# Moving the queries, scores and maxima of a second attention into the first FFN, and reordering what is left of it

**Trace summary.** How to read it: one execution, slowest core, us unless ns; L and a number is a source line. 1 busy time by engine, 2 the same in 40 slices (tenths; PEclk the granted TensorE clock), 3 DMA queues, 4 the chain that set the end, 5 groups by cost and what they waited for, 6 DMA issues and landing times. The chain is left out here.

```text
span 1237.7 us, 21602 instructions
## 1 busy us (share of the span) xinstructions
PE 1046.8 (85%) x7584; PEld 717.8 (58%) x7584; DVE 909.9 (74%) x2214; ACT 615.0 (50%) x1407; POOL 377.7 (31%) x661
## 2 busy tenths in 40 slices
PE   3768999999999999785799999999565866878877
PEld 1457788878888788663465666655333333444443
DVE  4578999999999988876556566666577576777875
ACT  2357777877777787774343332332343433122131
POOL 1736474647464745421000001003335331000000
PEclk9689999999999999987899999999766566988897
DMA  7235856565656584667400001100000000000000
GB/s 254 85 78 116 188 116 137 103 137 102 139 100 134 98 147 89 137 157 134 147 1 1 1 10 10 18 1 5 5 18 6 9 5 9 1 18 1 18 18 17
DMA packets 207211, 85.64 MB, mean 69 GB/s; under 512 B 166016, under 2 KB 199936, under 8 KB 206336
## 3 DMA queue, kind: packets, MB, share of 16 engines
q1 hardware_dynamic: 204656, 76.92, 29.5%
q10 hardware_dynamic: 2448, 7.35, 2.1%
HBM read 20.80 MB, written 2.10 MB: 18 GB/s over the span
## 5 line engine op out<-in xcount | busy, mean ns | idle before, releaser
L551 ACT ACTIVATE pk<-p,einvp 128x192 f16<-128x192 f32 (+1 forms) x256 | 109.1, 496 | 74.2 <-DVE einvp L949 74.2
L1830 PE MATMUL bV<-raw,va 128*128 128x256 f16 x832 | 106.7, 282 | 17.0 <-DMA raw<-pk 9.6
L686 ACT ACTIVATE e<-pS 128x512 f32<-128x512 f32 x64 | 38.1, 596 | 158.9 <-PE pS L285 158.9
L1275 DVE SCALAR_TENSOR_TENSOR e<-pP,e 128x512 f32<-128x512 f32 x64 | 44.1, 691 | 97.4 <-PE pP L285 91.5
L1632 POOL TENSOR_TENSOR qh<-qa,qh 128x512 f16<-128x512 f32 x64 | 74.1, 1158 | 132.0 <-ACT qh L523 131.9
L970 DVE SCALAR_TENSOR_TENSOR pk<-p,einvp,pk 128x192 f16<-128x192 f32 (+1 forms) x256 | 106.7, 478 | 10.4 <-ACT pk L551 8.8
L1830 PEld LDWEIGHTS bV<-raw,va 128*128 128x128 f16 x832 | 83.4, 101 | 31.0 <-DMA raw<-pk 10.1
L283 PE MATMUL bQ<-xT,parts 128*128 128x256 f16 x244 | 69.1, 283 | 20.7 <-DVE rv L923 12.5
L1636 POOL TENSOR_TENSOR qa<-qa,qs 128x512 f32<-128x512 f32 x64 | 81.2, 1270 | 0.3
L1814 PEld LDWEIGHTS bQ<-hsel,sq 128*128 128x128 f32 x488 | 62.6, 196 | 25.6 <-DVE qs L941 22.0
L786 ACT ACTIVATE e<-pS 128x512 f32<-128x512 f32 x40 | 23.8, 594 | 103.8 <-PE pS L285 103.7
(11 more groups left out here) (463 smaller groups left out, 3413.7 us busy)
## 6 DMA issues: line engine op xcount, KB each, us to landing
raw<-qh SPq DMA_DIRECT2D x256, 64.0 KB, 2.1
va<-va SPq DMA_DIRECT2D x40, 128.0 KB, 2.9
va<-vC SPq DMA_DIRECT2D x24, 128.0 KB, 3.1
raw<-in_w_q SPq DMA_DIRECT2D x2, 1024.0 KB, 13.8
raw<-in_w_kv SPq DMA_DIRECT2D x2, 1024.0 KB, 13.8
raw<-in_w_o SPq DMA_DIRECT2D x1, 2048.0 KB, 7.9
raw<-in_w_g ACTq DMA_DIRECT2D x1, 2048.0 KB, 9.7
raw<-in_w_u ACTq DMA_DIRECT2D x1, 2048.0 KB, 8.6
```

Source lines behind the costliest of these rows:

```text
L551: last = act.activation(pk[:, n % 2, hh, HI_AT[t]:HI_AT[t] + SPAN[t]], p[:, n % 2, hh, AT[t]:AT[t] + SPAN[t]], ACT.Copy, scale=einvp[:, n ...
L1275: dve.scalar_tensor_tensor(out=hh32[:, u % 2, :], in0=[bPa, bPb][u % 2][:, :], scalar=HS / WS, in1=sg[:, u % 2, :], op0=ALU.mult, op1=ALU. ...
L1830: last = pe.matmul(bV[:, t * 2 * P:(t + 1) * 2 * P], va[:, b % 2, of, cols], pT[:, r, :, turned, :], start=(k == 0), stop=(k == len(terms) ...
```

**Timings so far.**

| what | value |
|---|---|
| time, median of 3 | 1239.45 us (1236.9 to 1239.69) |
| profiled execution, its time | 1239.57 us |
| its span in the trace | 1237.7 us |
| busy: TensorE / VectorE / ScalarE / GpSimd | 1046.8 / 909.9 / 615.0 / 377.7 us |
| one batch of attention 1 on the chain of waits | 20.4 us |
| VectorE: one maximum (128x512), one low part of queries (128x512) | 0.68 / 0.68 us |
| ScalarE: one exponential (128x512), one high part (128x512) | 0.68 / 0.62 us |
| GpSimd: one low part of exponentials (128x512) | 1.16 us |
| last busy TensorE of FFN 0, first products of FFN 1 | about 870 us, about 1050 us |

**Reference program.**

```python
# layer 1 attention: 16 heads of 16, 64 context keys for each batch
q = _qdq(x) @ _qdq(wq).T + bq           # _qdq: int8 quantise and dequantise by row
kv = cond @ wkv.T + bkv
k, v = jnp.split(kv, 2, axis=-1)
attn = softmax(einsum('bnhd,bmhd->bhnm', q, k) * scale)
o = einsum('bhnm,bmhd->bnhd', attn, v).reshape(B, N, C)
out = _qdq(o) @ _qdq(wp).T + bp
# FFN of layer 0 (E = 2 experts, 1024 wide)
g = einsum('td,efd->etf', x, w_gate); u = einsum('td,efd->etf', x, w_up)
y = einsum('etf,edf->etd', silu(g) * u, w_down)
out = einsum('etd,te->td', y, onehot * top_w)
```

**Patch.** Queries, plain scores, maxima and their split of batches 0 to 5 are made inside FFN 0, in units 8 to 13 of groups 1 to 3; those of batches 6 and 7 in slots 1 to 5 of the attention loop. Queries are computed from dequantised float16 pairs (three products and a bias product) rather than from integers and a spread scale, so scale products, their copies and the multiplications by them go. Maxima are transposed by DMA. The queries of all batches have a place of their own, the turned scores have four PSUM banks rather than two, and exponentials two sets of buffers. In slot s TensorE makes all turned scores of batch s+1 and then PV of batch s; the output product lags by two slots and has twice the products. Norm, transposes and router logits of the first group of FFN 1 lie in the last slots. In groups 1 and 2 of FFN 0 the transposes of the next group's tokens go from unit 8 to unit 15.

```diff
+        q1T = flat[:, 0:4096].bitcast(F16).rearrange("p (b j k n) -> p b j k n", b=B, j=2, k=KC)
+        mxT = flat[:, 4096:5120].bitcast(BF16).rearrange("p (b t n) -> p b t n", b=B, t=NT)
+        xi = flat[:, 5120:6144].bitcast(F16).rearrange("p (b j n) -> p b j n", b=2, j=2)
+        kbh = flat[:, 6144:7168].bitcast(F16).rearrange("p (r k h n) -> p r k h n", r=2, k=KC, h=HC)
+        xqT = flat[:, 7168:8192].bitcast(F16).rearrange("p (r j t k n) -> p r j t k n", r=2, j=2, t=NT, k=KC)
+
+        spent = [parts[:, n, v, 0:2048] for n in range(3) for v in range(2)]
+        left = [parts[:, n, v, 2048:4096] for n in range(3) for v in range(2)]
+        e_odd = [piece.rearrange("p (i j n) -> p i j n", i=2, j=2) for piece in left[0:2]]
...
+        TURNED1, OUT1 = [bS0, bS1, bPa, bPb], [bV, bR]
         OUT_HEADS = [o[:, 0:HP1 * VW].rearrange("p (m c) -> p m c", c=VW) for o in OUT1]
         TOKENS_0 = [bQ, bM]
         TOKENS_1 = [bQ, bR]
-        TOKENS_2 = [bM, bR]
+        EARLY = B - 2
+
+        def score_bank(b, u):
+            return TOKENS_0[u % 2] if b < EARLY else bM
...
+                    if c and u == 6:
+                        token_hi(c - 1)
+                    if c and u == 8:
+                        queries1_hi(2 * c - 2)
+                        queries1_hi(2 * c - 1)
...
+            for slot in range(-1, B):
+                b = slot + 1
+                if slot == 2:
+                    queries1_hi(EARLY)
+                    queries1_hi(EARLY + 1)
+                if slot == B - 1:
+                    first_tokens_hi(1)
+                if b < B:
+                    exp1(b, 0)
+                    exp1(b, 1)
+                    exp1_hi(b, 0)
+                    exp1_hi(b, 1)
+                    exp1(b, 2)
+                    exp1(b, 3)
+                    if slot == 0:
+                        token_hi(NG - 1)
+                    exp1_hi(b, 2)
+                if slot >= 1:
+                    out_integers(slot - 1)
+                if b < B:
+                    exp1_hi(b, 3)
+                if slot == B - 2:
+                    first_tokens_hi(0)
...
+                        if u == 1:
+                            dequantised_lo(0)
+                            dequantised_lo(1)
+                        if u in (4, 5):
+                            keys1(u - 4)
                         if u == 7:
                             keys1_lo()
                     if c == 2 and u in (3, 4):
                         values1(u - 3)
                     if c:
-                        if u in (5, 6):
-                            token_stats(c - 1, 2 * (u - 5))
-                        if u == 7:
-                            token_sums(c - 1)
-                        if u in (10, 13):
-                            token_norms(2 * (c - 1) + (u == 13))
-                        if u in (11, 14):
-                            token_rounds(2 * (c - 1) + (u == 14))
-                        if u in (12, 15):
-                            token_clip()
-                    if not following:
-                        if u in (2, 3):
-                            quantise_weights(u - 2)
+                        if u == 1:
+                            token_stats(c - 1)
+                        if u == 3:
+                            token_norms(c - 1)
                         if u == 4:
-                            mixture()
-                        if u == FC + 2:
-                            weight_integers()
-                        if u == FC + 4:
-                            weight_scales()
+                            token_rounds()
+                        if u == 5:
+                            token_values()
+                        if u == 9:
+                            queries1_lo(2 * c - 2)
+                            queries1_lo(2 * c - 1)
+                        if 10 <= u < 14:
+                            b, two = 2 * c - 2 + (u - 10) // 2, 2 * (u % 2)
+                            score_max(b, two)
+                            score_max(b, two + 1)
+                            if two:
+                                split_max(b)
...
+            token_stats(NG - 1)
+            for slot in range(-1, B):
+                b = slot + 1
+                if slot == B - 1:
+                    first_tokens_lo(1)
+                if slot >= 1:
+                    out_norms(slot - 1)
+                if slot == 0:
+                    token_values()
+                if slot == 2:
+                    queries1_lo(EARLY)
+                    queries1_lo(EARLY + 1)
+                if slot == 3:
+                    score_max(EARLY, 1)
+                if slot == 4:
+                    score_max(EARLY, 3)
+                    split_max(EARLY)
+                if slot == 5:
+                    score_max(EARLY + 1, 1)
+                if slot == 6:
+                    group_scales(0)
+                if b < B:
+                    exp1_lo(b, 1)
+                if slot == -1:
+                    token_norms(NG - 1)
+                if slot == 2:
+                    score_max(EARLY, 0)
+                if slot == 3:
+                    score_max(EARLY, 2)
+                if slot == 4:
+                    score_max(EARLY + 1, 0)
+                if slot == 5:
+                    score_max(EARLY + 1, 2)
+                    score_max(EARLY + 1, 3)
+                    split_max(EARLY + 1)
+                if b < B:
+                    exp1_lo(b, 3)
+                if slot == -1:
+                    token_rounds()
+                if slot >= 2:
+                    out_update(slot - 2)
+                if slot == 4:
                     dve.wait_ge(s["a_upd"], TG // NT)
                     group_stats(0)
+                if slot == 5:
                     group_norms()
-                    group_scales(0)
-                out_norms(b)
+                if slot == B - 2:
+                    first_tokens_lo(0)
...
+            for g in range(NG - 1):
+                norm_scales(g)
+                token_lo(g)
+                if g == 1:
+                    values_lo(0)
+                    values_lo(1)
+                score_keys(2 * g)
+                score_keys(2 * g + 1)
+                add_bias(g)
+                if g == 0:
+                    keys1(0)
+            for b in range(1, 6):
+                keys1(b)
+            norm_scales(NG - 1)
+            for slot in range(-1, B - 1):
+                exp1_lo(slot + 1, 0)
+                exp1_lo(slot + 1, 2)
+                if slot == 0:
+                    token_lo(NG - 1)
+                if slot == 1:
+                    add_bias(NG - 1)
+                    keys1(6)
+                if slot == 2:
+                    keys1(7)
...
+            def queries1(b):
+                pe.wait_ge(s[XQT_IN[b % 2]], 16 * (b // 2 + 1))
+                if b in (0, 1):
+                    pe.wait_ge(s["a_kv1"], KC)
+                if b in (2, 3):
+                    pe.wait_ge(s["a_kv1"], KC + 2)
+                if b >= EARLY:
+                    pe.wait_ge(s["a_mx"], 4 * EARLY)
+                bank = TOKENS_0[b % 2]
+                for o in range(KC):
+                    cols = slice(o * P, (o + 1) * P)
+                    for k in range(KC):
+                        product(pe, bank[:, o * L:(o + 1) * L], [wdq[:, 0, j, k, cols] for j in range(2)],
+                                [xqT[:, b % 2, j, :, k, :] for j in range(2)], k == 0 and o == 0, False)
+                    last = pe.matmul(bank[:, o * L:(o + 1) * L], bq16[:, 0, cols], ones2[:, :], start=False, stop=True,
+                                     skip_group_check=True)
+                last.then_inc(s["a_q"], 1)
+
+            def scores1(b, u):
+                t, k = u // 2, u % 2
+                if u == 0:
+                    pe.wait_ge(s["a_qlo"], 2 * (b // 2) + 2)
+                    if b < EARLY:
+                        pe.wait_ge(s["a_kbh"], b + 1)
+                    else:
+                        pe.wait_ge(s["a_kbd"], b + 1)
+                if b >= EARLY:
+                    pe.wait_ge(s["a_mx"], 4 * b + u)
+                elif b % 2 or u >= 2:
+                    pe.wait_ge(s["a_mx"], 4 * b + u - 1)
+                keys = kbh[:, b % 2, k] if b < EARLY else keys_of(b)[:, 0, k]
+                pe.matmul(score_bank(b, u)[:, :], q1T[:, b, 0, k, t * P:(t + 1) * P],
+                          keys.rearrange("p h n -> p (h n)"), start=True, stop=True,
+                          skip_group_check=True).then_inc(s["a_s"], 1)
 
             def group0(c, following):
                 pe.wait_ge(s["fx_lo"], c * KC + KC)
@@ -1992,20 +2080,24 @@
                 for u in range(U + 2):
                     if u < U and (c or u >= 2):
                         gates0(c, u)
-                    if c in (1, 2) and u == 2:
+                    if c == 1 and u == 1:
+                        transpose_weights()
+                    if c == 1 and u == 3:
```

(170 more changed lines are left out.)

443 lines of the change are left out of this document (176 added, 267 removed).

**Predicted.** The prediction took attention 1 to be bound by a loop through the engines, not by one engine. From 1239 us it took 90 off for that stage and added 29 for FFN 0: 1178 us, range 1150 to 1208.

**After the run.** Run time went down by 4.2%.

The changed kernel takes 1188.26 us, median of 4 runs (1183.19 to 1194.24), beside 1239.57 us of the kernel before: a ratio of 0.9584 with a 95% interval of 0.953 to 0.9638. The profiled execution took 1183.19 us, with a span of 1181.4 us; so the traces differ by 56.3 us, 5 us more than the medians do, as the profiled execution was the fastest of the four.

A forecast was written before the change was run, and what follows sets the result against it.

The forecast's parts named there:

- a loop of waits in attention 1: Attention 1: a batch takes 20.4 us between transposed maxima, TensorE waiting about 4 us of it for VectorE's split maxima.
- A rival: Attention 1, posed with the reductions run: the gain is VectorE work that left; putting it back costs 20 us or more.
- The slot and the stage: Attention 1: 9.5 us a slot, about 90 us for the stage rather than 180, so about 90 us less.
- late work of batches 6 and 7: Attention 1: counted with eight slots and the first turned scores in about 90 us, without a price of its own.
- TensorE's own work in a slot: Attention 1: 32 products, 48 small PV ones and 8 output ones, 8.5, 1.3 and 1.7 us at low clock.
- Queries, scores and maxima in FFN 0: FFN 0: TensorE is full there, so moved work lengthens it; with waits, 29 us added in the sum.
- added columns: FFN 0: 14 products of 256 columns and 4 of 512 for each of six batches, about 14 us.
- 15 us for waits: FFN 0: later token transposes and waits for queries and maxima in TensorE's list, 5 us a group in three groups.
- VectorE had room: FFN 0: VectorE was said to have room for the work moved there; no size given.
- The wait of 7.6 us at the exit of attention 1: Exit of attention 1: TensorE's wait of 7.6 us was expected to go too.

**Why the prediction was right, and where its terms missed.**

The prediction was 1178 us with a range of 1150 to 1208; measured were 1188.26 us. The direction was right, the time lay in the range, and the mechanism, a loop of waits in attention 1, held; two terms of the sum were mis-sized, and a third cost stood in no term. Point by point:

**The loop.** The prediction said that attention 1 was bound by a loop through the engines and not by an engine's work: a batch's turned scores waited for its maxima, and the next batch's maxima came behind this batch's PV. The main cause of the gain is that this loop was cut: attention 1 fell from 175.7 to 96.6 us in the profiled runs, and 50 us of these 79 are idle time of TensorE (62.2 to 12.2 us). The other 29 us are busy time (113.5 to 84.4 us), from products that left the stage and from a higher mean clock (0.72 rather than 0.63), which no run parts. The loop was cut in two places, and both were needed. Taking plain scores and maxima out of the kernel before, and nothing else, brought 29.5 us (1238.1 to 1208.6 us) and left batches of 15.1 us in place of 20.4 us. At the low clock TensorE's own work filled 13.4 us of such a batch; one at a mean clock of 0.74 took 14.5 us with TensorE busy 11.0 us, and the chain of waits led through ScalarE, GpSimd's low parts, its bias addition and its token scales back to TensorE. Taking only the lead of the turned scores over PV out of the changed kernel, with VectorE's list adapted to it, cost 28 us (1191.1 to 1219.3 us); with VectorE's list left as it was it cost 43 us (1234.1 us), nearly all of the gain. By stages in the traces: 175.7 us before, 144.7 without the maxima, 127.1 in the changed kernel without the lead, 94.9 with it. The 17.6 us in the middle are what else changed (queries and token scales out of the stage, norms and token transposes of FFN 1 into its last slots) and were not tested apart.

**Work or dependency.** A rival was that VectorE's work, having left the stage, made it shorter. Thirty-two reductions put back into the slots, as many as the maxima of eight batches and with nobody waiting for them, added 17.9 us to VectorE's busy time and cost 6 us by the medians and 12.5 us in the stage by the traces. So dependency is the larger part; but with the loops gone, VectorE is close to a limit in the fast slots, of whose 8.0 us it is busy 7.7, and the same slot took 10.7 us with the reductions put back. In the changed kernel:

```profile
929.90:937.90 8.00, 7.81 (x92) 4.68 (x90) 7.68 (x18) 5.23 (x9) 5.67 (x5) 1.00 0.07 15
```

**The slot and the stage: the term that missed on one side.** The prediction gave 9.5 us a slot, some late work of batches 6 and 7, about 90 us for the stage and 90 us less than before; the stage took 96.6 us, 79 us less. Slots at 2.4 GHz were better than said, 8.0 and 9.0 us, but the one at the low clock took 11.9 us. The late work was dearer: the slot with the last queries took 18.5 us and the one that waits for the last maxima 14.6 us, with a mean clock of 0.53 and 0.65.

TensorE's own work in a slot was priced at 11.5 us at the low clock and near 6 us at the high one. For the turned scores, thirty-two products at 0.21 us would be 6.7 us and not the 8.5 us that it gave; but 8.5 is the right size, since three of them and the one with the maxima took 1.07 us, and all 32 took 8.6 us. The high clock doesn't halve them: they took 5.1 us there, and TensorE was busy 7.8 us in the slot of 8.0 us. Of the 11 us between the two differences, 4 are bookkeeping: the prediction took the stage before from rounded ends, as 180 us, and it was 175.7.

**Queries, scores and maxima in FFN 0: the term that missed on the other side.** The prediction priced the added columns at 14 us and added 15 us for waits. The columns were right and the waits were not: over the four groups TensorE was busy 15.1 us more (275.5 against 260.3 us) and the stage took 18.1 us more, so waits brought 3 us. TensorE's busy time in the four groups, after and then before:

```profile
sum 286.20, PE 275.45 PEld 166.79 DVE 202.99 ACT 94.12 POOL 65.02; mean PE 68.86 PEld 41.70 DVE 50.75 ACT 23.53 POOL 16.25
```

```profile
sum 268.00, PE 260.33 PEld 158.07 DVE 162.15 ACT 88.73 POOL 20.32; mean PE 65.08 PEld 39.52 DVE 40.54 ACT 22.18 POOL 5.08
```

VectorE took 41 us more there, and TensorE's idle time in the stage grew by only 3 us, so VectorE had room, as the prediction said. With scores and maxima of the first six batches left out of FFN 0, the stage was 3.6 us shorter for 4.9 us less of TensorE's work, where two traces of the changed kernel differ by 1.6 us in it.

**Not in the sum.** The stretch from the router logits to unit 4 of FFN 1 grew from 20.5 to 27.5 us. TensorE's idle time in it grew from 3.5 to 7.7 us and its busy time from 17.0 to 19.8 us. The norms of the last batch now stand in VectorE's list between two steps of the router (3.4 us), and TensorE, idle from 989.0 to 992.9 us for VectorE, starts again at the low clock (0.43 us for 512 columns rather than 0.22). The wait of 7.6 us at the exit of attention 1, which the prediction counted as gone, is gone, but this wait of 3.9 us came in behind it.

The sum with the measured terms: -79.1 + 18.1 + 7.0 + 0.4 and -2.8 ahead of FFN 0 give the -56.3 us of the traces. Against the predicted -90 and +29, the stage gave 11 us less than forecast and the router cost 7 us that the sum didn't have, while FFN 0 cost 11 us less, mostly by the waits that were overpriced. That these errors nearly cancel is luck: they leave 5 of the 10 us by which the time was missed. The other 5 us are that the profiled execution was faster than the median (the runs span 1183 to 1194 us).

**What to carry to other kernels.**

When TensorE waits in every turn for the same result, cut that dependency, but look at once for the next loop: here the second was only 5 us a batch shorter than the first, and cutting the first alone brought 29.5 us where the whole change brought 47 to 51 us. Let the engine whose list goes through all stages work one batch ahead, and write the other engines' lists for that order; a list left in the wrong order cost 15 us here. Work moved into a stage that TensorE fills costs its columns (15.1 us here), and what another engine with room there does for it is nearly free (41 us of VectorE's work came with 3 us of idle TensorE).

**What the hardware showed beyond that.**

TensorE's clock stayed at the low level through 17.5 us of unbroken work. It had been full and fell at about 900.8 us, 1.8 us after a wait of 2.1 us for a low part had ended. After the next wait of 2.2 us, for a DMA, TensorE worked from 910.5 us without a gap, on the queries of batches 6 and 7 and, from 917.4 us, on turned scores (stretches and instructions of the changed kernel's trace):

```profile
910.50:928.00 17.50, 17.46 (x91) 7.99 (x92) 11.13 (x18) 7.24 (x13) 8.21 (x7) 0.50 0.08 15
...
926.00:928.40 2.40, 2.40 (x34) 1.89 (x34) 0.00 (x0) 2.24 (x4) 1.03 (x1) 0.57 0.00 0
928.40:931.00 2.60, 2.41 (x35) 1.50 (x34) 2.37 (x6) 0.01 (x1) 2.60 (x4) 1.00 0.25 50
```

```profile
926.68 1.70 PE L2150 MATMUL bQ<-wdq,parts 128*128 128x256 f16 x8
928.22 0.38 PE L2068 MATMUL bM<-parts,raw 128*128 128x512 f16 x1
```

The clock rose at about 928.1 us, at the end of the output products, with small PV products just before them and just behind. The same turned scores take 8.6 us at 1.2 GHz (917.4 to 926.0) and 5.1 us at 2.4 GHz (929.6 to 934.8). The page "TensorE: Matmul & The Clock Gate" of the Trainium skill, section "What's actually happening", says that activity releases the throttle. In this stretch TensorE was busy throughout and the clock stayed low, which does not agree with that, and why is open.

Some of VectorE's instructions take longer beside GpSimd's. Its two multiplications of 128x256 in the norms, which read and write SBUF alone, take 0.62 us together, but 3.48 us where GpSimd's elementwise work lies beside them. Its multiplications that read PSUM (line 1403) take 0.42 us beside GpSimd as they do alone (timelines of the changed kernel; GpSimd is idle at 918.4 and at 962.5 us):

```profile
904.64 2.57 POOL L1749 TENSOR_TENSOR raw<-axn,raw 128x1024 f16<-128x1024 f32 x1
905.54 0.42 DVE L1403 TENSOR_TENSOR parts<-bV,ors 128x256 f32<-128x256 f32 x1
...
908.46 3.48 DVE L1413 TENSOR_SCALAR parts<-parts,osi 128x256 f32<-128x256 f32 x2
909.41 2.38 POOL L1782 TENSOR_TENSOR x<-x,gbp 128x1024 f32<-128x1024 f32 x1
...
918.38 0.62 DVE L1413 TENSOR_SCALAR parts<-parts,osi 128x256 f32<-128x256 f32 x2
...
962.53 0.42 DVE L1403 TENSOR_TENSOR parts<-bV,ors 128x256 f32<-128x256 f32 x1
```

The page "SBUF — State Buffer" of the Trainium skill, section "SBUF: two separate sides", says that VectorE and GpSimd share a pair of ports, and that of the instructions that need it the one that starts first holds it to its end; the trace agrees, with 2.9 us lost in one such meeting. No run here took GpSimd's work away to test it.
